# Writing a gate's sigmoid as tanh of half the argument, and moving part of its matmuls into it

## What was changed

The gate's activation becomes `tanh(x / 2)` in place of `sigmoid(x)`. As sigmoid(x) = 0.5 + 0.5 tanh(x / 2), the queries are halved once (`halved`), the sum over the queries of each batch is taken once (`query_sum`), and it is added to the gate's sums batch by batch (`shift`). Because the query features are halved, the product that makes `qg` is doubled as it is drained (`twice_plus_row`).

Apart from that, only node tile 0 is computed ahead of a gate; tile 1 is moved into lane M at the gate's start (`rest_of_nodes`). The first two batches' queries are rounded, split and moved to the stack in a stage of their own (`GateQueries`), ahead of `hg`. The last three chunks of alpha are cut in two: the part over `H1` is computed in lane M during the gate (`partial_alpha`), the part over `H3` after it (`rest`), and their sum goes through a sigmoid in `GateMix`. In `fc1` the grouping of three drains (`together=True`) is dropped.

```diff
--- before.py
+++ after.py
@@ -528,13 +528,13 @@
 
 class LinearTiles(Stage):
 
-    def __init__(self, lane, x, tiles, panels, drain, after=(), drain_after=(), rows=()):
+    def __init__(self, lane, x, tiles, panels, drain, after=(), drain_after=(), rows=(), fetch=True):
         super().__init__(lane)
         self.x, self.panels, self.drain, self.after, self.drain_after = x, panels, drain, after, drain_after
         self.turns = [(t, g, lane.tile("V")) for t in tiles for g in range(len(panels))]
         for panel in panels:
             panel.freed = self.turns[-1][2].filled
-        self.loads = list(rows) + panels
+        self.loads = list(rows) + (panels if fetch else [])
         self.ready = {t: tile.drained for t, g, tile in self.turns}
         self.done = self.turns[-1][2].drained
         self.time = 4 * 6 * COLS / 2400 * len(self.turns)
@@ -925,6 +925,38 @@
         yield self.time
 
 
+class GateQueries(Stage):
+
+    time = 0.0
+
+    def __init__(self, lane, qg, parts, stacks, arrived, after=()):
+        super().__init__(lane)
+        self.qg, self.after = qg, after
+        self.high, self.low = parts
+        self.high_bytes, self.low_bytes = self.high.bitcast(F32), self.low.bitcast(F32)
+        self.stacks = [s.rearrange("p (h d) -> p h d", h=2).bitcast(F32) for s in stacks]
+        self.arrived = arrived
+        self.rounded, self.split = lane.mark("A"), lane.mark("V")
+
+    def a(self, act):
+        wait_all(act, self.after)
+        act.activation(self.high, self.qg[:, 0, :], ACT.Copy).then_inc(*self.rounded.by)
+        yield 0.0
+
+    def v(self, dve):
+        wait_all(dve, self.after)
+        dve.wait_ge(*self.rounded.at)
+        dve.tensor_tensor(self.low, self.qg[:, 0, :], self.high, ALU.subtract).then_inc(*self.split.by)
+        yield 0.0
+
+    def s(self, sp):
+        wait_all(sp, self.after)
+        sp.wait_ge(*self.split.at)
+        for b in range(2):
+            GateSum.move_queries(sp, self.stacks[b], self.high_bytes, self.low_bytes, b, self.arrived[b][0])
+        yield 0.0
+
+
 class GateSum(Stage):
 
 
@@ -939,10 +971,10 @@
     QUERIES = 3
 
     def __init__(self, lane, hg, hg_parts, qg, qg_parts, q, query_bank, out, z, pairs, stacks, arrived, unit_time,
-                 pool_nodes, query_ready, after=()):
+                 pool_nodes, first_queries, query_ready, node_ready, query_sums, after=()):
         super().__init__(lane)
         self.hg, self.qg, self.q, self.out, self.after = hg, qg, q, out, after
-        self.query_ready = query_ready
+        self.query_ready, self.node_ready, self.query_sums = query_ready, node_ready, query_sums
         self.hg_high, self.hg_low = hg_parts
         self.qg_high, self.qg_low = qg_parts
         self.queries = [query_bank[:, i * self.QUERIES * L:(i + 1) * self.QUERIES * L].rearrange(
@@ -956,10 +988,10 @@
         self.arrived, self.unit_time, self.pool_nodes = arrived, unit_time, pool_nodes
         self.tiles = [[lane.tile("A") for _ in range(4)] for _ in self.UNITS]
         self.hg_rounded = [lane.mark("A")]
-        self.qg_rounded = [lane.mark("A")]
-        self.hg_split, self.qg_split = [lane.mark("V")], [lane.mark("V")]
+        self.qg_rounded = [first_queries.rounded]
+        self.hg_split, self.qg_split = [lane.mark("V")], [first_queries.split]
         self.multiplied = [lane.mark("P") for _ in self.UNITS]
-        self.summed = []
+        self.summed, self.shifted = [], []
         for i, (b, c) in enumerate(self.UNITS):
             if c == 3 and b == 3:
                 self.hg_rounded.append(lane.mark("A"))
@@ -969,10 +1001,13 @@
                 self.qg_split.append(lane.mark("V"))
             if i >= 1:
                 self.summed.append(lane.mark("V"))
+            if i > KC and i % KC == 1:
+                self.shifted.append(lane.mark("V"))
         self.summed.append(lane.mark("V"))
+        self.shifted.append(lane.mark("V"))
 
         self.used = [self.tiles[b * KC + KC - 1][3].filled for b in range(B)]
-        self.done = self.summed[-1]
+        self.done = self.shifted[-1]
         self.time = self.START + len(self.UNITS) * unit_time + 0.5
 
     def arrival(self, b):
@@ -980,12 +1015,19 @@
         sem, before = self.arrived[b % 2]
         return sem, before + self.MOVES * (b // 2 + 1)
 
+    @staticmethod
+    def move_queries(sp, stack, high, low, b, sem):
+        for h in range(2):
+            a = (b % 2) * L + h * LH
+            sp.dma_start(stack[0:LH, h, :], high[a:a + LH, :]).then_inc(sem, 16)
+            sp.dma_start(stack[2 * LH:3 * LH, h, :], low[a:a + LH, :]).then_inc(sem, 16)
+
     def s(self, sp):
         wait_all(sp, self.after)
-        yield 3.0
+        yield 1.0
         for b in range(B):
             if b >= 2:
-                yield (self.START - 3.0) * (b == 2) + (10.5 if b == 2 else 2.0 if b % 2 else 10.0) * self.unit_time
+                yield (self.START - 1.0) * (b == 2) + (10.5 if b == 2 else 2.0 if b % 2 else 10.0) * self.unit_time
                 sp.wait_ge(*self.used[b - 2].at)
             sem, stack = self.arrived[b % 2][0], self.stack_bytes[b % 2]
             if b % 4 == 0:
@@ -994,12 +1036,10 @@
             twice = lambda ap: ap.unsqueeze(1).to_broadcast([NB, 2, D])
             sp.dma_start(stack[NB:2 * NB, :, :], twice(self.hg_high_bytes[a:a + NB, :])).then_inc(sem, 16)
             sp.dma_start(stack[3 * NB:P, :, :], twice(self.hg_low_bytes[a:a + NB, b // 4, :])).then_inc(sem, 16)
-            if b % 2 == 0:
-                sp.wait_ge(*self.qg_split[b // 2].at)
-            for h in range(2):
-                a = (b % 2) * L + h * LH
-                sp.dma_start(stack[0:LH, h, :], self.qg_high_bytes[a:a + LH, :]).then_inc(sem, 16)
-                sp.dma_start(stack[2 * LH:3 * LH, h, :], self.qg_low_bytes[a:a + LH, :]).then_inc(sem, 16)
+            if b >= 2:
+                if b % 2 == 0:
+                    sp.wait_ge(*self.qg_split[b // 2].at)
+                self.move_queries(sp, stack, self.qg_high_bytes, self.qg_low_bytes, b, sem)
 
     def t(self, pe):
         yield self.START
@@ -1017,6 +1057,7 @@
 
     def round_nodes(self, act, t):
 
+        act.wait_ge(*self.node_ready[t].at)
         if t:
             act.wait_ge(*self.arrival(4 * t - 2))
             act.wait_ge(*self.arrival(4 * t - 1))
@@ -1024,18 +1065,15 @@
 
     def round_queries(self, act, j):
 
-        if j:
-            act.wait_ge(*self.query_ready[j].at)
-            act.wait_ge(*self.arrival(2 * j - 2))
-            act.wait_ge(*self.arrival(2 * j - 1))
+        act.wait_ge(*self.query_ready[j].at)
+        act.wait_ge(*self.arrival(2 * j - 2))
+        act.wait_ge(*self.arrival(2 * j - 1))
         act.activation(self.qg_high, self.qg[:, j, :], ACT.Copy).then_inc(*self.qg_rounded[j].by)
 
     def a(self, act):
-        yield 3.0
         wait_all(act, self.after)
         self.round_nodes(act, 0)
-        self.round_queries(act, 0)
-        yield self.START - 2.0
+        yield self.START + 1.0
         for i, (b, c) in enumerate(self.UNITS):
             if c == 2 and b == 3:
                 self.round_nodes(act, 1)
@@ -1048,7 +1086,7 @@
                 n, h = divmod(q, 2)
                 act.wait_ge(*tile.filled.at)
                 act.activation(z[:, n * NB // 2:(n + 1) * NB // 2, h * LH:(h + 1) * LH],
-                               tile.ps.rearrange("p (n l) -> p n l", l=LH), ACT.Sigmoid).then_inc(*tile.drained.by)
+                               tile.ps.rearrange("p (n l) -> p n l", l=LH), ACT.Tanh, scale=0.5).then_inc(*tile.drained.by)
                 if h:
                     yield self.unit_time / 2
 
@@ -1097,12 +1135,17 @@
         z = self.nodes(i, 0, NB)
         dve.tensor_reduce(self.out[:, c, b * NB:(b + 1) * NB], z, AX.X, ALU.add).then_inc(*self.summed[i].by)
 
+    def shift(self, dve, b):
+
+        x = self.out[:, :, b * NB:(b + 1) * NB]
+        dve.wait_ge(*self.summed[b * KC + KC - 1].at)
+        dve.tensor_tensor(x, x, self.query_sums[:, :, b:b + 1].to_broadcast([P, KC, NB]), ALU.add).then_inc(
+            *self.shifted[b].by)
+
     def v(self, dve):
-        yield 3.0
+        self.copy_queries(dve, 0)
         self.split_nodes(dve, 0)
-        self.split_queries(dve, 0)
-        self.copy_queries(dve, 0)
-        yield self.START + 0.3
+        yield self.START + 3.3
         for i, (b, c) in enumerate(self.UNITS):
             if c == 3 and b == 3:
                 self.split_nodes(dve, 1)
@@ -1116,8 +1159,11 @@
             self.lane.step("V", dve, dve.tensor_tensor(z, z, q, ALU.mult))
             if i >= 1:
                 self.sum_up(dve, i - 1)
+            if i > KC and i % KC == 1:
+                self.shift(dve, b - 1)
             yield self.unit_time
         self.sum_up(dve, len(self.UNITS) - 1)
+        self.shift(dve, B - 1)
 
 
 class GateTanh(Stage):
@@ -1145,16 +1191,27 @@
 
     time = 2.0
 
-    def __init__(self, lane, alpha, change, h, out):
-        super().__init__(lane)
```

(72 more changed lines are left out.)

## The computation

```python
def _gate(h, q, Wg, bg, Wq, bq):
    B, L, F = q.shape                      # 8, 64, 768
    N = h.shape[0] // B                    # 32
    h3 = h.reshape(B, N, F)
    hg = jnp.einsum('bnf,gf->bng', h3, Wg[:, :F])
    qg = jnp.einsum('blf,gf->blg', q, Wg[:, F:]) + bg
    attn = jax.nn.sigmoid(hg[:, :, None, :] + qg[:, None, :, :])
    qi = jnp.einsum('bnlf,blf->bnf', attn, q)
    alpha = jax.nn.sigmoid(jnp.einsum('bnf,gf->bng', h3, Wq[:, :F]) + jnp.einsum('bnf,gf->bng', qi, Wq[:, F:]) + bq)
    hn = alpha * jnp.tanh(qi) + (1.0 - alpha) * h3
    return hn.reshape(B * N, F)
...
h = jax.nn.relu(_rgcn(x, W_rel1, W_root1, b1, src, dst, edge_type))
h = _gate(h, query_embs, Wg, bg, Wq, bq)
h = jax.nn.relu(_rgcn(h, W_rel2, W_root2, b2, src, dst, edge_type))
h = _gate(h, query_embs, Wg, bg, Wq, bq)
```

## Baseline

| | before |
| --- | --- |
| median time | 1690.99 us |
| the profiled execution's own time | 1688.3 us |
| its span | 1686.2 us |
| granted TensorE clock, mean over the span | 0.937 |
| TensorE busy | 1497.9 us (89%) |
| VectorE busy | 913.4 us (54%) |
| ScalarE busy | 493.8 us (29%) |
| GpSimd busy | 600.1 us (36%) |

### Its profile

How to read it: one execution, slowest core, us unless ns; L and a number is a source line. 1 busy time by engine, 2 the same in 40 slices (tenths; PEclk the granted TensorE clock), 3 DMA queues, 4 the chain that set the end, 5 groups by cost and what they waited for, 6 DMA issues and landing times.

```text
span 1686.2 us, 17290 instructions
## 1 busy us (share of the span) xinstructions
PE 1497.9 (89%) x6750; PEld 1095.9 (65%) x6765; DVE 913.4 (54%) x1451; ACT 493.8 (29%) x881; POOL 600.1 (36%) x364
## 2 busy tenths in 40 slices
PE   6999988869998899989999889889999798769897
PEld 3576645547676666779976758555757757536674
DVE  5632869992115789662335641642357755883314
ACT  0004774541007876344400012300212120331113
POOL 0001867880006789469800026200006620000442
PEclk9999996779999999989999599999998899979899
DMA  4334312403324346264223043013424013111400
GB/s 176 141 131 139 104 47 66 129 30 141 140 94 150 116 147 206 75 253 169 86 103 150 0 146 136 10 62 154 168 105 167 29 41 132 70 51 36 192 0 19
DMA packets 30464, 181.74 MB, mean 108 GB/s; under 512 B 4640, under 2 KB 5152, under 8 KB 13736
## 3 DMA queue, kind: packets, MB, share of 16 engines
q1 hardware_dynamic: 30384, 180.64, 29.7%
HBM read 167.25 MB, written 0.79 MB: 100 GB/s over the span
## 4 chain that ended last, share of the span: by engine, by line
PE 57%; issue 22%; DVE 11%; ACT 5%; POOL 5%; DMA 1%; SPq 0%; DVEq 0%; ACTq 0%; POOLq 0%
PE bank L500 18%; PE bank L425 7%; PE bank L341 4%; PE bank L1013 4%; PE bank L343 4%; PE bank L342 4%; DVE arena L1098 2%; PE bank L2676 2%; ACT arena L1050 2%; POOL arena L1080 2%; POOL later_weight_low L295 2%; PE bank L548 2%; PE bank L1852 1%; PE bank L842 1%; PE bank L1649 1%
## 5 line engine op out<-in xcount | busy, mean ns | idle before, releaser
L500 PE MATMUL bank<-panel,arena 128*128 128x384 f32 x1392 | 473.1, 492 | 10.8 <-DVE arena L2196 2.8
L1080 POOL TENSOR_TENSOR arena<-arena 128x1536 f32<-128x1536 f32 (+1 forms) x96 | 322.8, 3387 | 274.1 <-ACT arena L1050 273.8
L500 PEld LDWEIGHTS bank<-panel,arena 128*128 128x128 f32 x1392 | 264.4, 192 | 182.1 <-issue 5.1
L425 PE MATMUL bank<-arena,panel 128*128 128x256 f32 x1116 | 262.6, 385 | 22.4 <-ACT arena L2538 14.1
L425 PEld LDWEIGHTS bank<-arena,panel 128*128 128x128 f32 x1116 | 212.7, 193 | 60.0 <-issue 14.1
L1050 ACT ACTIVATE arena<-bank 128x512 f32<-128x512 f32 x384 | 202.2, 604 | 125.7 <-PE bank L1013 80.3
L1098 DVE TENSOR_REDUCE arena<-arena 128x32 f32<-128x2048 f32 x96 | 219.4, 2286 | 4.3 <-POOL arena L1080 1.1
L649 POOL TENSOR_TENSOR small_g<-small_g,exponents 128x2 f32<-128x2 f32 (+1 forms) x12 | 15.3, 1277 | 527.5 <-DVE small_g L705 527.4
L1013 PE MATMUL bank<-gate_pairs,gate_stack 128*128 128x512 f32 x384 | 164.3, 520 | 33.9 <-ACT arena L1050 30.1
L295 POOL TENSOR_TENSOR later_weight_low<-panel,later_weight_high 128x384 fp32r<-128x384 f32 x108 | 118.6, 1134 | 52.8 <-ACT later_weight_high L289 52.8
L1013 PEld LDWEIGHTS bank<-gate_pairs,gate_stack 128*128 128x128 f32 x384 | 77.6, 206 | 81.7 <-ACT arena L1050 39.3
(11 more groups left out here) (356 smaller groups left out, 2295.3 us busy)
## 6 DMA issues: line engine op xcount, KB each, us to landing
panel<-in_panels SPq DMA_DIRECT2D x128, 1152.0 KB, 6.1
row_pair<-in_rows SPq DMA_DIRECT2D x15, 384.0 KB, 8.8
row<-in_rows SPq DMA_DIRECT2D x12, 384.0 KB, 6.3
gate_stack<-node_high SPq DMA_DIRECT2D x16, 192.0 KB, 2.8
gate_stack<-node_low SPq DMA_DIRECT2D x16, 192.0 KB, 3.1
gate_stack<-query_high SPq DMA_DIRECT2D x32, 96.0 KB, 2.2
gate_stack<-query_low SPq DMA_DIRECT2D x32, 96.0 KB, 2.2
arena<-in_x SPq DMA_DIRECT2D x2, 768.0 KB, 5.5
```

What stands on the lines that cost most here:

```text
L425: mm = pe.matmul(ps, w[:, c, o * P:(o + 1) * P], x[:, c, :], start=start, stop=stop)
L500: mm = pe.matmul(ps, x[:, c, t * P:(t + 1) * P], w[:, c, :], start=start, stop=stop)
L1080: pool.tensor_tensor(z, z, q, ALU.mult).then_inc(*self.multiplied[i].by)
```

## On the chip

Run time went down by 1.0%.

The change took the kernel from 1690.99 to 1675.44 us (medians; after: 1671.13 to 1675.84 in five runs). The medians are 15.6 us apart. The ratio of after to before is 0.9898, with a 95% interval from 0.9875 to 0.9922, which stands for 13 to 21 us; the forecast was 30.

The account below looks back on a forecast made before the run. Gates bound by TensorE, full beside plain matmuls, and ScalarE's table loads. First gate 10 + 8 + 2, second 11 + 2 and 2 of moved work, less 5: 30 us off 1691, so 1661 us, range 1642 to 1684.

Parts of the forecast that it names:

- the table loads: ScalarE in both gates: nearly all of 35 loads (45 us) go, saving 10 us in the first gate, 11 in the second.
- the additions: 16 small VectorE additions in the gates; with late sigmoid hop, halving and query sums about 5 us on the path.
- the moves: Half the node and 18 of 54 alpha matmuls into each gate: serial pieces 31 us shorter, second gate returns nearly 15.6.
- most are off the path: Both gates: most of the 35 ScalarE table loads (45 us) delay nothing; on the path they cost 10 and 11 us.
- the term of the second: Second gate: removing table loads saves 11 us on the path, most of TensorE's idle there.
- The rival: Fc1's 24 Gelu chunks each pay two loads: 61 us more ScalarE, about 30 on path, about 1700 us; slower: 0.07.

## Review

### Why the prediction was right, and where its sum was wrong

The forecast was 1661 us in a range from 1642 to 1684, faster; 1675.44 us lies in it, and the direction held. The gain was half of the forecast, 15.6 us against 30. Its cause is the table loads that ScalarE no longer makes, worth 24.5 us by themselves; VectorE additions that wait for GpSimd took back 11 to 16 of them, and the moves of matmuls brought about 2, which is within the noise of these runs. Two terms of the sum are to blame for the missing half, the additions and the moves, and that the time still fell inside the range owes something to the range's width.

- **The table loads: right, but too small for the second gate.** The forecast had the Exp and the tanh share a table and expected the same of the Gelu, so that nearly all of 35 loads of 1.283 us would go, and put their cost on the path at 10 us in the first gate and 11 in the second. (Two of the 35 lay elsewhere, at 0.7 and 1085.2 us.) The kernel before has no Exp and no Gelu next to a tanh, so this was the author's assumption. The kernel after bears it out for tanh with either: no load in the first gate, where ten Exps stand among the tanhs, and one in the second, ahead of the first of 24 Gelus. It doesn't hold for all three at once: the same trace has a load of 1.283 us at 726.97 us, between an Exp (L1508) and the next Gelu (L1624). Of 42 loads in the kernel 12 were left. The sigmoid replaced by a bare tanh, with nothing to make up for it and the moves left out, also has 12 and took 1666.34 us, 24.5 us under the kernel before in the same rounds (ratio 0.9869, 0.9835 to 0.9903). Its first gate lost 17 loads (21.8 us of ScalarE) and ended 9.4 us earlier; its second lost 15 of 16 (19.2 us) and was 18.0 us shorter. So "most are off the path" held for the first gate alone, and the term of the second, 11 us, was the one that was too small. The rival, that Gelu and tanh share no table and the ungrouped Gelu chunks pay two loads each, fell: ScalarE alternates between the two chunk by chunk in the stretch of the second gate that fc1 shares, and after the load ahead of the first Gelu (493.13 us in the kernel with the bare tanh) there is none. TensorE's busy time there rose from 49.01 to 56.70 us of 58. A switch in that stretch of the kernel before took 1.31 us from the end of one activation to the start of the next, so the load is nearly all of it.
- **The additions: the mechanism was missed, and this is the main cause of the missing half.** The forecast took 16 small VectorE additions as cheap and gave 5 us on the path to them, the late sigmoid, the halving and the sums together. They took 28.5 us of VectorE in the kernel after, 0.36 to 3.32 us each for the same 192 elements per partition. With nothing changed but the query sums' place, a PSUM bank in place of SBUF, each took 0.345 us, 5.5 us in all, and the kernel took 1659.26 us in place of 1675.44 (13.1 of these 16.2 us lie in the stretches up to the end of the gates' tail, the rest where nothing was changed). Without the moves the same edit brought 1677.38 down to 1665.06 us, which is as fast as the kernel that has no additions at all. So the additions wait for GpSimd's multiplies, mostly of 3.2 to 3.6 us, when both inputs lie in SBUF: in the kernel after, all 14 additions that started during a GpSimd multiply ended 0.21 or 0.22 us behind its end. The runs show the wait, and that one input in PSUM ends it; what in the chip makes an addition wait they don't show. The kernel before had this wait already (its split of the query rows, on inputs in SBUF, took 0.95 us or up to 4.17), and it copied the queries to a PSUM bank for its own multiply; both could be read before the forecast.
- **The moves: the starts got shorter, the rest of the term was wrong.** The forecast gave the moves 14 us net, 10 up to the second relations (8 for a third of alpha's matmuls taken from behind the first gate, 2 for the first queries) and 4 from there on (2 for moved work of the second gate that would not come back, 2 for the queries). With the sigmoid kept and only the moves made, the kernel took 1689.97 us against 1690.86 (ratio 0.9996, 0.9978 to 1.0013). It was 4.0 us faster up to the second relations and 5.2 us slower from there to the end of the tail. The starts did get shorter, by 4.4 and 7.4 us. But the piece behind the first gate stayed at 27.8 us (27.4 before): in the kernel after, transposes of the mix lane stand in it, and a late sum and sigmoid end it with 5.28 us of waiting. And the tail behind the second gate grew by 11.5 us, from 33.4 to 44.9, with matmuls of fc2 that had been done inside the gate before. That TensorE would give the moved work back there, as it was full, was forecast and held, more fully than the sum had it. Part of the result belongs to that one kernel: it has four table loads more than the kernel before. With the tanh and the sums in PSUM the same moves are worth 5.8 us, 3.1 of them in the stretches that they touch.
- **The sum.** The runs add up: 24.5 us from the loads, less 11.0 for the waiting additions (1666.34 to 1677.38), plus 1.9 from the moves (1677.38 to 1675.44) is 15.4 us. With the sums in PSUM it is 24.5, plus 1.3, plus 5.8, which is 31.6 us. The forecast's 1661 us is near the 1659.26 us of the kernel in which the additions don't wait; that is luck in part, since its 21 us for the loads were too few and its 14 us for the moves too many.

What stays open: which of the moves earns the 5.8 us once the waits are gone, as the kernels with and without the split of alpha (1659.26 and 1664.05 us) have overlapping intervals. In their profiles the split takes 6.1 us off the piece behind the first gate, puts 5.1 us on the tail, and ends the first gate itself 6.2 us earlier, at a mean granted clock of 0.91 in place of 0.88; whether the clock is the reason is not shown, and the forecast had no term for it. Up to 5.6 us between profiled executions lie behind the gates, in work that no change touches.

### What to carry to other kernels

Before an instruction is added to VectorE beside a busy GpSimd, look at where its inputs lie, not at its size: here, with two SBUF inputs, the addition took 1.78 us in the mean and up to 3.32, nearly a whole GpSimd multiply (mostly 3.2 to 3.6 us), not its own 0.35 us; with the small operand that all of them read in PSUM, the 16 additions took 5.5 us in place of 28.5. Price table loads by the stretch in which ScalarE alternates between two functions while TensorE idles behind it (here 15 loads, 19.2 us, for 18.0 us of the second gate), and look for a formula whose function follows the others of the stretch without a load, as tanh did here. Work moved into a stretch in which TensorE was already full came out again behind it (36 of fc2's instructions, 11.6 us): read the tail, not only the start that got shorter.

### What the runs showed of the hardware that was not expected

- One VectorE addition of 128x192 took 0.345 us with one input in PSUM, and between 0.357 and 3.320 us with both in SBUF, with GpSimd multiplies of mostly 3.2 to 3.6 us running beside it. The wait doesn't show as idle time: the trace counts it as VectorE's busy time (28.5 against 5.5 us for the same additions). Its sign is one shape with a wide spread of durations.
- Exp and tanh in the first gate of the kernel after (ten Exps among 192 tanhs) followed one another on ScalarE without a table load, and Gelu and tanh in the second (24 Gelus) with one, ahead of the first Gelu. In the kernel before, a sigmoid in the tanh's place cost a load of 1.283 us each way, 33 in the two gates. Between an Exp and a Gelu there was a load in either kernel (742.70 us before, 726.97 us after).
